# One order of events for the front of a graph layer: units beside transposes, and the maxima of three heads beside the projection

## The chip, the cores and the metric

One core of a Trainium2 chip runs the whole program. The metric is the device time of one execution in microseconds (us), the median of several runs.

## The reference, cut to what matters

A graph attention layer over 1250 nodes stands at the front. `x` is normalised row by row and projected; each of four heads of 512 columns gives two scores per node; per destination node the greatest score over its edges is wanted before the softmax.

```python
h = (x @ W).reshape(N, H, C)
al_s = jnp.einsum('nhc,hc->nh', h, a_src)
al_d = jnp.einsum('nhc,hc->nh', h, a_dst)
e = jax.nn.leaky_relu(al_s[src] + al_d[dst], NEG_SLOPE)
m = jax.ops.segment_max(e, dst, num_segments=N)
ex = jnp.exp(e - m[dst])
...
```

41,250 edges (40,000 and one loop per node) come as lists `src`, `dst`. A second such layer with one head of 768 columns follows, then self-attention and a mixture of experts, which the change leaves as they are.

## The kernel before, in words

The program is written engine by engine, in stages ("blocks"); each engine runs its own list in order, and semaphores tie the lists together. At a stage's end all engines meet. Line numbers are those of the kernel before.

`count_and_project` (L620) is the first stage. Three jobs run in it.

- **The count.** `EdgeCount` turns the edge lists into a matrix `CT` of edge counts (source by destination). 64 groups of five tiles of 125 edges: ScalarE makes five one-hots of the keys (`act_keys`, L409, tile `e_iota` in), GpSimd or, for every fourth group, VectorE the one-hots of the sources (L390, L397), TensorE multiplies them (`pe_group`, L590), and VectorE adds the window that comes out into `CT` (`dve_piece`, L484 and L487). Four groups may be under way. `dve_end` closes the count and adds the loops (L558).
- **The input.** `x` is loaded whole (L82), its statistics are taken on VectorE (L777, L781), it is normalised there (L769), turned by TensorE in 18 "turns" of up to four 128x128 transposes (L834), and split into a high and a low float16 part by ScalarE (L725) and VectorE (L764).
- **The projection.** W comes head by head (`load_head`, L616), is scaled and split by ScalarE (L719) and VectorE (L757). 40 "units" (head, tile of 128 rows) of 18 products each (L74 to L76) fill one of four banks; ScalarE copies the high part (L748), VectorE takes two reductions with the attention vectors (L816) and the low part (L819).

The order is written out by hand: seven groups of the count, all 18 turns with a group after every third, then the 40 units, of which the first 26 have two groups ahead of them; ScalarE makes the one-hots for unit n+1 before it copies unit n.

`edge_maxima` (L866) is the next stage, once for four heads ("m1") and later for the second layer's one head ("m2"). It turns the scores into rows (L950), spreads each row over all partitions by a product with a selector (L960, ScalarE copies it, L1011), makes a mask from `CT` (ScalarE L996, in m2 VectorE L917), turns the mask tile by tile (ten 128x128 transposes, L975), lets ScalarE copy it from PSUM to SBUF while it scales it (L1026, L1027), and takes for each tile and head one reduction over 1280 columns on VectorE (L932): 40 in m1, 10 in m2. A few steps (L938 to L943), ten transposes (L979) and copies (L1031) make the offsets that the aggregation behind it starts with (L1090).

Of the kernel before, what the change touches and what calls it, by code (L numbers as in the profile page):

```python
# [24 lines left out]
P = 128  # L25
N = 1250
# [262 lines left out]
class EdgeCount:  # L289
# [12 lines left out]
    def __init__(self, nc, s, scope, parts_space, key_space, src_space):  # L302
# [22 lines left out]
        self.iota_i = sb("iota_i", [P, KEYS + 1], I32)  # L325
        self.iota = sb("iota", [P, KEYS + 1], F16)
        self.upper = sb("upper", [P, 2, KEYS], F32)
        self.loaded = sem("loaded")
        self.iota_ready = sem("iota_ready")
        self.dve_order = sem("dve_order")  # L330
# [47 lines left out]
    def pool_begin(self, pool):  # L378
        pool.iota(self.iota_i[:, :], pattern=[[1, KEYS + 1]], base=0, channel_multiplier=0).then_inc(self.iota_ready, 1)
        pool.wait_ge(self.keys_made, 1)  # L380
# [4 lines left out]
    def pool_sources(self, pool, g):  # L385
        if g >= self.SLOTS:

            pool.wait_ge(self.group_used, g - self.SLOTS + 1)
# [4 lines left out]
    def dve_sources(self, dve, g):  # L393
        if g >= self.SLOTS:

            dve.wait_ge(self.group_used, g - self.SLOTS + 1)
# [15 lines left out]
    def dve_begin(self, dve):  # L412
# [3 lines left out]
        dve.tensor_copy(s.sel[:, :, :], s.ident[0:8, 0:8].unsqueeze(2).to_broadcast([8, 8, P]))  # L416
        self.link(dve, dve.memset(extent[:, :], 0.0))
        dve.wait_ge(self.iota_ready, 1)
        dve.tensor_copy(self.iota[:, :], self.iota_i[:, :])
# [48 lines left out]
        dve.tensor_scalar(key, key, -1.0, 0.5, ALU.mult, ALU.add).then_inc(self.keys_made, 1)  # L468

    def dve_piece(self, dve, g):  # L470

        if g == 0:
            dve.wait_ge(self.windows_ready, 3)
            dve.wait_ge(self.keys_made, 1)
        column = dve.value_load(self.window_i[0:1, g:g + 1, 0], min_val=0, max_val=N - 1)
# [144 lines left out]
def count_and_project(nc, s, x_dram, xt, weights, att_src, att_dst, h_hi, h_lo, attention):  # L620
# [11 lines left out]
    FIRST_GROUPS = 12  # L632
    GROUPS_A_UNIT = 2
    COUNT_UNITS = (GROUPS_E - FIRST_GROUPS) // GROUPS_A_UNIT
    SPLIT_AT = 5
    turns = [(c, g) for g in range(3) for c in range(DC)]
    width = [512, 512, NPAD - 1024]
    assert COUNT_UNITS < (heads - 1) * NT
    with ExitStack() as scope:
# [7 lines left out]
        split_w = x[:, :, :].rearrange("p t d -> p (t d)").bitcast(F16)[:, 0:4 * kc * cols].rearrange(  # L647
            "p (i a k n) -> p i a k n", i=2, a=2, k=kc)
# [5 lines left out]
        def w_lo(j):  # L654
# [3 lines left out]
        product = x[:, :, :].rearrange("p t d -> p (t d)")[:, 2 * kc * cols:2 * (kc + 1) * cols].rearrange(  # L658
            "p (i n) -> p i n", i=2)
# [6 lines left out]
        x_loaded = sem("x_loaded")  # L666
# [6 lines left out]
        turned = sem("turned")  # L673
        x_hi_ready = sem("x_hi_ready")
        x_lo_ready = sem("x_lo_ready")
        w_hi_ready = sem("w_hi_ready")
        w_lo_ready = sem("w_lo_ready")
        summed = sem("summed")
        hi_ready = sem("hi_ready")
        lo_ready = sem("lo_ready")  # L680
        block = scope.enter_context(nc.Block())

        def groups_of(n):

            first = FIRST_GROUPS + n * GROUPS_A_UNIT
            return range(first, first + GROUPS_A_UNIT) if n < COUNT_UNITS else ()

        @block.sync
        def _(sp):
            count.load(sp)  # L690
            sp.wait_ge(pads_zeroed, 1)
            load_nodes(sp, x, x_dram, x_loaded)
            for j in range(heads):
# [3 lines left out]
                load_head(sp, w32, weights, j, cols, w_loaded)  # L697
                if j >= 2:

                    sp.wait_ge(lo_ready, NT * (j - 1))  # L700
# [5 lines left out]
        def _(pool):  # L706
            count.pool_begin(pool)
            for g in range(GROUPS_E):
# [4 lines left out]
        def _(act):  # L713
            def split(j):
                act.wait_ge(w_loaded, 16 * (j + 1))
                if j >= 3:

                    act.wait_ge(summed, NT * (j - 1))
                act.activation(w_hi(j), w32[:, :, :], ACT.Copy, scale=WSCALE).then_inc(w_hi_ready, 1)  # L719

            def high(n):
                c, g = turns[n]
                w = width[g]
                act.wait_ge(turned, n + 1)
                act.activation(xt_hi[:, c, g * 512:g * 512 + w], s.ps[n % 4][:, 0:w], ACT.Copy).then_inc(x_hi_ready, 1)  # L725

            for g in range(4):
# [3 lines left out]
            split(0)  # L731
            for g in range(4, 7):
                count.act_keys(act, g)
            for n in range(len(turns)):
                high(n)
                if n % 3 == 2 and 7 + n // 3 < FIRST_GROUPS:
                    count.act_keys(act, 7 + n // 3)
            for g in groups_of(0):
                count.act_keys(act, g)
            for n in range(heads * NT):  # L740
                j, t = divmod(n, NT)
                for g in groups_of(n + 1):
                    count.act_keys(act, g)
                act.wait_ge(summed, n + 1)
                if n == (heads - 1) * NT:

                    act.wait_ge(count.counted, 1)
                act.activation(h_hi[:, t, j * cols:(j + 1) * cols], s.ps[n % 4][:, 0:cols], ACT.Copy,  # L748
                               scale=1 / WSCALE).then_inc(hi_ready, 1)
                if t == SPLIT_AT and j + 1 < heads:  # L750
                    split(j + 1)

        @block.vector
        def _(dve):
# [5 lines left out]
            def low(n):  # L760
                c, g = turns[n]
                w = width[g]
                dve.wait_ge(x_hi_ready, n + 1)
                dve.tensor_tensor(xt_lo[:, c, g * 512:g * 512 + w], s.ps[n % 4][:, 0:w],  # L764
                                  xt_hi[:, c, g * 512:g * 512 + w], ALU.subtract).then_inc(x_lo_ready, 1)

# [2160 lines left out]
```

## Time and profile before

| | us |
|---|---|
| median of 3 runs | 2188.51 (2188.41 to 2189.61) |
| the profiled execution | 2190.95 |
| its span | 2189.2 |
| TensorE busy | 1761.3 (80%) |
| VectorE busy | 1304.8 (60%) |
| ScalarE busy | 1113.9 (51%) |
| GpSimd busy | 646.0 (30%) |
| m1, the stage of the maxima of four heads, from 273.3 to | 362.4 |

The span is one execution taken by the hardware profiler; busy is the time in which an engine worked on instructions. The page's chain of what ended last explains only the end of the program, so the front is read by its stages: how busy each engine is in a stretch, what its idle time waited for, and TensorE's granted clock, 1.00 for 2.4 GHz and 0.50 for 1.2 GHz.

### The profile page before, as it was taken

The numbers are of one execution on the slowest core, as the hardware profiler recorded it, in microseconds if no ns is written. First come the engines' busy times: TensorE is split into PE (matmuls) and PEld (weight loads), VectorE is DVE, ScalarE is ACT, GpSimd is POOL, SyncE is SP. The second block draws the span as 40 slices with busy tenths as digits, with TensorE's granted clock in tenths as the row PEclk, the third lists the DMA queues.
The fourth block names the chain that finished last, engine by engine and source line by source line (L and its number), as shares of the span: only waits on it lengthen the run. The fifth ranks groups of instructions, "written<-read, shape, count | busy, mean of one in ns | idle before, by whom it ended". The sixth has DMA issues, their size and how long they took to land. (4 is left out here: it accounts for less than half of the span.)

```text
span 2189.2 us, 31569 instructions
## 1 busy us (share of the span) xinstructions
PE 1761.3 (80%) x11538; PEld 986.8 (45%) x11539; DVE 1304.8 (60%) x2268; ACT 1113.9 (51%) x2007; POOL 646.0 (30%) x725
## 2 busy tenths in 40 slices
PE   4899952999997899579649898989899974348992
PEld 2455421555554466345325444445454442325661
DVE  8577557877774311386356768676857545636324
ACT  4888143877773200364414666666666912435430
POOL 6696000533341000042201424242424502420003
PEclk9799955999999899589779999999999987569996
DMA  3011000011001611031240000000000012178436
GB/s 120 34 39 40 1 0 22 12 34 34 32 32 62 209 40 34 1 107 44 95 134 23 23 1 23 1 22 1 8 1 1 1 44 80 45 270 284 156 110 232
DMA packets 78568, 134.26 MB, mean 61 GB/s; under 512 B 10598, under 2 KB 49766, under 8 KB 78416
## 3 DMA queue, kind: packets, MB, share of 16 engines
q1 hardware_dynamic: 72432, 105.84, 14.3%
q0 software_dynamic: 5984, 26.39, 3.6%
q8 instruction: 96, 1.57, 0.3%
q14 instruction: 56, 0.46, 0.1%
HBM read 85.37 MB, written 46.83 MB: 60 GB/s over the span
## 5 line engine op out<-in xcount | busy, mean ns | idle before, releaser
L1947 POOL TENSOR_TENSOR a_p_lo<-a_work,a_p_hi 128x416 f16<-128x416 f32 (+3 forms) x220 | 216.7, 1009 | 437.4 <-ACT a_p_hi L2013 437.4
L1140 POOL TENSOR_TENSOR x<-g_work,g_p_hi 128x416 f16<-128x416 f32 (+1 forms) x120 | 122.3, 1039 | 336.1 <-ACT g_p_hi L1134 335.3
L2059 DVE TENSOR_REDUCE a_maxima<-bank 128x1 f32<-128x418 f32 (+3 forms) x360 | 196.0, 586 | 28.4 <-PE bank L2148 25.5
L2004 ACT ACTIVATE a_work<-bank 128x416 f32<-128x416 f32 (+2 forms) x360 | 165.8, 513 | 51.6 <-PE bank L2170 50.6
L390 POOL TENSOR_SCALAR h_hi<-e_iota,e_table 125x128 f16<-125x128 f16 x240 | 157.6, 675 | 46.0 <-PE bank L590 26.3
L2013 ACT ACTIVATE a_p_hi<-a_work 128x832 f16<-128x832 f32 (+2 forms) x180 | 161.6, 898 | 5.2
L74 PE MATMUL bank<-g_p_hi,h_hi 128*128 128x416 f16 (+1 forms) x480 | 163.6, 341 | 0.0
L76 PE MATMUL bank<-g_p_hi,h_lo 128*128 128x416 f16 (+1 forms) x480 | 163.1, 340 | 0.0
L75 PE MATMUL bank<-x,h_hi 128*128 128x416 f16 (+1 forms) x480 | 163.1, 340 | 0.0
L2148 PE MATMUL bank<-a_k,a_q 128*128 128x418 f16 (+3 forms) x360 | 110.8, 354 | 54.8 <-DVE a_k L2047 27.4
L409 ACT ACTIVATE h_lo<-e_iota,e_table 125x241 f16<-125x241 f16 x320 | 126.9, 488 | 18.9 <-DVE e_table L468 18.9
L2169 PE MATMUL bank<-a_q,a_k 128*128 128x416 f16 (+2 forms) x360 | 125.1, 347 | 8.4 <-DVE a_q L2063 8.4
L74 PE MATMUL bank<-p_w_hi,p_x_hi 128*128 128x384 f16 (+1 forms) x320 | 105.5, 330 | 23.5 <-DMA p_x_lo<-hidden_lo 23.5
L2170 PE MATMUL bank<-a_q,a_k 128*128 128x416 f16 (+2 forms) x360 | 123.9, 344 | 0.0
L75 PE MATMUL bank<-p_w_lo,p_x_hi 128*128 128x384 f16 (+1 forms) x320 | 105.4, 329 | 0.0
L76 PE MATMUL bank<-p_w_hi,p_x_lo 128*128 128x384 f16 (+1 forms) x320 | 105.3, 329 | 0.0
L1873 DVE TENSOR_TENSOR a_p_lo<-a_work,a_p_hi 128x832 f16<-128x832 f32 (+1 forms) x70 | 72.0, 1029 | 42.0 <-ACT a_p_hi L2013 41.7
L932 DVE CUSTOM_DVE_ANT_0 m_shifted<-m_mask,x 128x1280 f32<-128x1280 bf16 (+1 forms) x50 | 74.6, 1492 | 34.3 <-ACT m_mask L1027 21.7
L2148 PEld LDWEIGHTS bank<-a_k,a_q 128*128 128x128 f16 (+1 forms) x360 | 35.6, 101 | 131.2 <-DVE a_maxima L2059 71.1
L1122 DVE SCALAR_TENSOR_TENSOR g_work<-g_work,CT 128x832 f32<-128x832 f32 (+3 forms) x85 | 89.9, 1058 | 2.0 <-ACT g_work L1116 1.3
L1134 ACT ACTIVATE g_p_hi<-g_work 128x832 f16<-128x832 f32 (+3 forms) x85 | 69.0, 814 | 41.6 <-PE bank L76 30.2
L2643 POOL DMA_INDIRECT arena<-slot_out,slot_of x20 | 21.0, 1048 | 221.1 <-DMA slot_out<-x_y 215.3
(355 smaller groups left out, 4743.3 us busy)
## 6 DMA issues: line engine op xcount, KB each, us to landing
x_w<-in_L_ffn_W SPq DMA_DIRECT2D x48, 384.0 KB, 4.1
slot_rows<-a_stack SPq DMA_DIRECT2D x2, 5184.0 KB, 23.7
x_row<-slot_rows SPq DMA_DIRECT2D x27, 384.0 KB, 3.9
slot_out<-x_y SPq DMA_DIRECT2D x27, 384.0 KB, 2.4
x<-in_x SPq DMA_DIRECT2D x2, 3456.0 KB
qkv_w<-in_L_ffn_Wqkv SPq DMA_DIRECT2D x18, 384.0 KB, 3.4
p_w<-in_L_gnn_W SPq DMA_DIRECT2D x4, 1536.0 KB, 6.8
w<-in_L_gnn_W SPq DMA_DIRECT2D x16, 384.0 KB, 5.7
```

The costliest lines, as they stand in the source:

```text
L74: pe.matmul(out, lhs_hi, rhs_hi, start=first, stop=False)
L75: pe.matmul(out, lhs_hi, rhs_lo, start=False, stop=False)
L76: return pe.matmul(out, lhs_lo, rhs_hi, start=False, stop=last)
L390: pool.tensor_scalar(self.src_slots(g)[:, j, :], self.iota[0:TILE_E, 0:P], self.table[0:TILE_E, g, 1, j:j + 1], None, ALU.is_equal).then_i ...
L409: act.activation(self.key_slot(g * GROUP + j), self.iota[0:TILE_E, :], ACT.Sign, bias=self.table[0:TILE_E, g, 0, j:j + 1]).then_inc(self.k ...
L1947: ins = pool.tensor_tensor(p_lo[0:r, n % RING, hd, 0:w], work[0:r, n % RING, hd, 0:w], p_hi[0:r, n % RING, hd, 0:w], ALU.subtract)
L2004: ins = act.activation(work[0:r, n % RING, hd, 0:w], s.ps[2 * (n % 2) + hd][0:r, 0:w], ACT.Exp, scale=scale)
L2013: act.activation(p_hi[0:r, n % RING, :, 0:w], work[0:r, n % RING, :, 0:w], ACT.Copy).then_inc(hi_ready, 1)
L2059: ins = dve.tensor_reduce(maxima[0:rows(t), hd * NT + t, g:g + 1], bank[0:rows(t), 0:w], AX.X, ALU.max)
L2148: ins = pe.matmul(bank[0:rows(t), 0:w], q1[:, i % 2, hd, t * P:t * P + rows(t)], k1[:, i % 2, hd, at:at + w], start=True, stop=True)
L2169: pe.matmul(out, k1[:, i % 2, hd, keys], q1[:, i % 2, hd, at:at + w], start=True, stop=False)
L2170: ins = pe.matmul(out, k2[:, i % 2, hd, keys], q2[:, i % 2, hd, at:at + w], start=False, stop=True)
```

## The change

The first stage gets one list of 58 "events", turns and units, and every engine walks it: six turns, then units 0 to 7 with two turns behind units 0, 1, 2, 4, 5 and 6, then the other 32 units. Four groups of the count lead; an even turn carries one group, a unit two, until they are used up at unit 25. W's first head is loaded ahead of `x`, which comes in four pieces; GpSimd makes W's low part for head 0 from a copy that ScalarE scales in place; ScalarE casts the iota; some small VectorE work is moved.

From the event after the count, jobs of `edge_maxima` stand behind units: behind unit (2,7) the rows of heads 0 and 1 and their six spreads, behind the next four units masks of 3, 3, 2 and 2 tiles with two reductions each, behind (3,2) rows and spreads of head 2, behind (3,3) to (3,7) two tiles each with one reduction. A mask is now 1e30 where there is no edge and VectorE reads it from PSUM: the copies by ScalarE (L1026, L1027) are gone, in m1 and m2 too. `edge_maxima` is left with one head in m1.

```diff
+    LEAD_GROUPS = 4
+    SPLIT_AT = (8, 5, 5)
...
+    events = [("turn", n) for n in range(DC)]
+    for t in range(8):
+        events.append(unit_of(0, t))
+        first = DC + 2 * (t if t < 3 else t - 1)
+        if t != 3 and first < len(turns):
+            events += [("turn", n) for n in range(first, min(first + 2, len(turns)))]
+    events += [unit_of(*divmod(n, NT)) for n in range(8, heads * NT)]
...
+        take = 2 if event[0] == "unit" else 1 - event[1] % 2
+        groups[e], waiting = waiting[0:take], waiting[take:]
+    counted_at = 1 + max(e for e in range(len(events)) if groups[e])
...
+    maxima[e] = row_jobs(0, 2) + spread_jobs(0, 0, 2) + spread_jobs(1, 0, 2)
+    plan = [mask_jobs(0, 2, tiles) for tiles in (range(0, 3), range(3, 6), range(6, 8), range(8, 10))]
+    plan += [row_jobs(2, 1) + spread_jobs(2, 2, 1)]
+    plan += [mask_jobs(2, 1, tiles) for tiles in (range(0, 2), range(2, 4), range(4, 6), range(6, 8), range(8, 10))]
...
         @block.gpsimd
...
+            pool.wait_ge(w_scaled, 1)
+            for k in range(kc):
+                ins = pool.tensor_tensor(w_lo(0)[:, k, :], w32[:, k, :], w_hi(0)[:, k, :], ALU.subtract)
...
         @block.scalar
...
+            def make_mask(m):
+
+                _, first, k, t = jobs[m]
...
+                act.activation(mask_t[:, masks_to(m) % 2, :, 0:rows(t)], s.CT[:, :, t * P:t * P + rows(t)], ACT.Relu,
+                               scale=NO_EDGE, bias=barrier[:, 0:1]).then_inc(mask_made, 1)
...
+            for e in range(len(events)):
+                if e + 1 < len(events):
+                    for g in groups[e + 1]:
+                        count.act_keys(act, g)
+                event(e)
+                for job in maxima[e]:
+                    m = number[job]
+                    if job[0] == "mask":
+                        make_mask(m)
+                    else:
+                        copy_row(m)
...
         @block.vector
...
+                    ins = dve.tensor_tensor_reduce(out=junk[0:r, 0:N], in0=spread_of[j][0:r, 0:N],
+                                                   in1=job_banks(m).bitcast(BF16)[0:r, 0:N], scale=1.0,
+                                                   scalar=NO_EDGE * 2, op0=ALU.subtract, op1=ALU.max,
+                                                   accum_out=greatest[0:r, t, j:j + 1])
...
         @block.tensor
...
+                if m >= 2:
+
+                    if kinds[m - 2] == "mask":
+                        pe.wait_ge(mask_done, masks_to(m - 2))
+                    else:
+                        pe.wait_ge(row_copied, copies_to(m - 2))
...
+            for e in range(len(events)):
+                for g in groups[e]:
+                    count.pe_group(pe, g)
...
+                event(e)
+                for job in maxima[e]:
+                    maxima_job(number[job])
...
-            edge_maxima(nc, s, "m1", HEADS, attention, source02, offsets)
+            edge_maxima(nc, s, "m1", HEADS - 1, HEADS, attention, source02, greatest, barrier, offsets)
```

ScalarE's list around the first units, before (L409 the one-hots of the count, five per group; L725 the copy of a turn; L748 the copy of a unit):

```order
L725 ACTIVATE xt_hi<-bank 128x256 x3
L409 ACTIVATE h_lo<-e_iota,e_table 125x241 x5
L725 ACTIVATE xt_hi<-bank 128x256 x3
L409 ACTIVATE h_lo<-e_iota,e_table 125x241 x20
L748 ACTIVATE h_hi<-bank 128x512
L409 ACTIVATE h_lo<-e_iota,e_table 125x241 x10
L748 ACTIVATE h_hi<-bank 128x512
```

The same place now (L413 the one-hots, L803 a turn's copy, L812 a unit's copy), units (0,1) and (0,2):

```order
L812 ACTIVATE h_hi<-bank 128x512
L803 ACTIVATE xt_hi<-bank 128x512
L413 ACTIVATE h_lo<-e_iota,e_table 125x241 x10
L803 ACTIVATE xt_hi<-bank 128x512
L413 ACTIVATE h_lo<-e_iota,e_table 125x241 x5
L812 ACTIVATE h_hi<-bank 128x512
```

The ten one-hots of the next unit stand behind the copy of a turn, and no longer right behind the copy of a unit.

ScalarE's list in the last head's units, now (L826 makes a mask):

```order
L812 ACTIVATE h_hi<-bank 128x512
L826 ACTIVATE e_table<-CT,barrier 128x1280 x2
L812 ACTIVATE h_hi<-bank 128x512
L826 ACTIVATE e_table<-CT,barrier 128x1280 x2
L812 ACTIVATE h_hi<-bank 128x512
```

and TensorE's beside it (L1018 turns two masks; L74 to L76 are a unit's products):

```order
L74 MATMUL bank<-x,xt_hi 128x512
L75 MATMUL bank<-x,xt_hi 128x512
L76 MATMUL bank<-x,xt_lo 128x512
L1018 MATMUL bank<-ident_bf,e_table 128x128 x20
L74 MATMUL bank<-x,xt_hi 128x512
```

Before, only L748 stood between two units there, and no L975 between their products. GpSimd's list now begins its one-hots (L392) behind six subtractions (L781):

```order
L380 IOTA e_upper 128x241
L777 MEMSET x 32x768
L781 TENSOR_TENSOR h_lo<-p_w,h_hi 128x512 x6
L392 TENSOR_SCALAR h_hi<-e_iota,e_table 125x128 x240
L675 UNCONDITIONAL_BRANCH
```

The subtractions were one instruction of VectorE before (L757, for head 0).

## Rows read from the trace of the kernel before

**Rows 1.** Stretches: length, busy by engine (instructions), TensorE's clock, DMA share, GB/s.

```profile
core 0: us, PE busy (x) PEld busy (x) DVE busy (x) ACT busy (x) POOL busy (x), PEclk, DMA share, GB/s
...
78.00:216.30 138.30, 132.86 (x720) 71.59 (x719) 101.39 (x241) 116.28 (x277) 113.55 (x178) 0.96 0.10 32
216.30:273.30 57.00, 54.36 (x252) 24.46 (x250) 34.09 (x90) 11.61 (x16) 0.00 (x0) 1.00 0.00 1
273.30:362.40 89.10, 35.01 (x144) 19.41 (x145) 60.91 (x87) 33.19 (x43) 0.00 (x0) 0.50 0.00 0
```

**Rows 2.** Timeline, a unit in the count: start, length, engine, instruction [idle before].

```profile
201.34 1.20 PE L590 MATMUL bank<-h_lo,h_hi 125*128 125x241 f16 x10
...
206.27 1.20 PE L590 MATMUL bank<-h_lo,h_hi 125*128 125x241 f16 x10
206.47 0.60 ACT L748 ACTIVATE h_hi<-bank 128x512 f16<-128x512 f32 x1 [0.46 <-PE bank L76]
206.96 3.96 ACT L409 ACTIVATE h_lo<-e_iota,e_table 125x241 f16<-125x241 f16 x10
...
207.30 0.38 PE L74 MATMUL bank<-x,xt_hi 128*128 128x512 f16 x1
```

**Rows 3.** Timeline of VectorE in m1: reductions, and the last one.

```profile
303.60 1.49 DVE L932 CUSTOM_DVE_ANT_0 m_shifted<-m_mask,x 128x1280 f32<-128x1280 bf16 x1
...
305.13 1.49 DVE L932 CUSTOM_DVE_ANT_0 m_shifted<-m_mask,x 128x1280 f32<-128x1280 bf16 x1
...
355.98 1.49 DVE L932 CUSTOM_DVE_ANT_0 m_shifted<-m_mask,x 98x1280 f32<-98x1280 bf16 x1
```

**Rows 4.** Stretches, columns as in rows 1: the loads at the start.

```profile
0.00:20.00 20.00, 5.46 (x17) 3.42 (x18) 13.51 (x43) 1.28 (x1) 1.04 (x7) 1.00 0.81 277
```

**Rows 5.** Timeline, the start: one-hots, W's high part, normalising, first transposes.

```profile
22.41 33.40 POOL L390 TENSOR_SCALAR h_hi<-e_iota,e_table 125x128 f16<-125x128 f16 x45 [19.77 <-DVE e_table L468]
...
32.79 2.75 ACT L719 ACTIVATE h_hi<-p_w 128x3072 f16<-128x3072 f32 x1
...
37.30 2.76 DVE L769 TENSOR_SCALAR x<-x,p_moments,p_inverse 128x768 f32<-128x768 f32 x4
...
41.97 2.77 PE L834 MATMUL bank<-ident,x 128*128 128x128 f32 x12
```

**Rows 6.** Groups of GpSimd, 363 to 500 us: count | busy, mean ns | idle before.

```profile
L1140 POOL TENSOR_TENSOR x<-g_work,g_p_hi 128x416 f16<-128x416 f32 x35 | 35.8, 1042 | 46.6 <-ACT g_p_hi L1134 46.3
```

**Rows 7.** Timeline of TensorE: later transposes, the first unit's first product, what follows it.

```profile
47.48 0.60 PE L834 MATMUL bank<-ident,x 128*128 128x128 f32 x4
...
78.00 0.63 PE L74 MATMUL bank<-h_hi,xt_hi 128*128 128x512 f16 x1
...
84.03 1.20 PE L590 MATMUL bank<-h_lo,h_hi 125*128 125x241 f16 x10
```

**Rows 8.** Stretches of TensorE alone: length, busy (instructions), clock, DMA share, GB/s.

```profile
114.00:116.00 2.00, 0.36 (x3) 1.00 0.01 4
116.00:118.00 2.00, 0.92 (x5) 0.62 0.62 126
...
302.00:340.00 38.00, 7.47 (x60) 0.50 0.00 1
```

**Rows 9.** Timeline, the end of the count: the loops are added.

```profile
223.11 1.87 DVE L558 TENSOR_TENSOR CT<-CT,ident 128x128 uint16<-128x128 uint16 x9
```

**Rows 10.** Timeline of m1: nine spreads, two tiles' masks turned, a mask of two tiles.

```profile
283.02 13.56 PE L960 MATMUL bank<-m_att_rows,sel 8*128 8x512 f32 x18
...
299.37 2.50 PE L975 MATMUL bank<-ident_bf,m_mask_t 128*128 128x128 bf16 x20 [1.61 <-ACT m_mask_t L996]
...
301.84 2.43 ACT L996 ACTIVATE m_mask_t<-CT,ones 128x2560 bf16<-128x2560 uint16 x1
```

**Rows 11.** Timeline of VectorE in m2: first reduction, a mask, last reduction.

```profile
901.33 1.49 DVE L932 CUSTOM_DVE_ANT_0 m_shifted<-m_mask,x 128x1280 f32<-128x1280 bf16 x1 [9.06 <-ACT m_mask L1027]
...
904.74 0.83 DVE L917 TENSOR_SCALAR m_mask_t<-CT 128x2560 bf16<-128x2560 uint16 x1
...
918.98 1.49 DVE L932 CUSTOM_DVE_ANT_0 m_shifted<-m_mask,x 98x1280 f32<-98x1280 bf16 x1 [0.26 <-DVE m_greatest L932]
```

More of the change, by code:

```diff
@@ L727, in _, with event @@
-            for g in range(4):
+            def event(e):
+                kind, *what = events[e]
+                act.wait_ge(product_done, e + 1)
+                if kind == "turn":
+                    c, g = turns[what[0]]
+                    w = width[g]
+                    act.activation(xt_hi[:, c, g * 512:g * 512 + w], bank(e)[:, 0:w], ACT.Copy).then_inc(hi_copied, 1)
+                    return
+                j, t = what
+                if (j, t) == (1, 4):
+                    act.wait_ge(event_done, at[unit_of(0, NT - 1)] + 1)
+                if (j, t) == (heads - 1, 0):
+                    act.wait_ge(count.counted, 1)
+                act.activation(h_hi[:, t, j * cols:(j + 1) * cols], bank(e)[:, 0:cols], ACT.Copy,
+                               scale=1 / WSCALE).then_inc(hi_copied, 1)
+                if j + 1 < heads and t == SPLIT_AT[j]:
+                    split(j + 1)
@@ L730, in _ @@
             act.activation(deviation[:, :], variance[:, :], ACT.Sqrt).then_inc(deviation_ready, 1)
-            split(0)
-            for g in range(4, 7):
+            for g in groups[0]:
                 count.act_keys(act, g)
[L734 to L751, printed above, removed]
+            for e in range(len(events)):
[9 more added lines that the diff above has]
+                        copy_row(m)
         @block.vector
@@ L788, in _ @@
             dve.reciprocal(inverse[:, :], deviation[:, :]).then_inc(dve_step, 1)
[L789 removed]
+            dve.wait_ge(dve_step, 4)
             normalize(0, 4)
[L791 to L801 removed]
@@ L838, in _, with event @@
-            count.pe_begin(pe)
-            for g in range(7):
-                count.pe_group(pe, g)
-            for n in range(len(turns)):
-                turn(n)
-                if n % 3 == 2 and 7 + n // 3 < FIRST_GROUPS:
-                    count.pe_group(pe, 7 + n // 3)
-            for n in range(heads * NT):
-                j, t = divmod(n, NT)
-                for g in groups_of(n):
-                    count.pe_group(pe, g)
-                if n == COUNT_UNITS:
-                    count.pe_end(pe)
+            def event(e):
+                kind, *what = events[e]
+                if e >= 4:
+                    pe.wait_ge(event_done, e - 3)
+                if kind == "turn":
+                    c, g = turns[what[0]]
+                    pe.wait_ge(normed, min(4 * g + 4, NT))
+                    for t in range(4 * g, min(4 * g + 4, NT)):
+                        ins = pe.transpose(bank(e)[:, (t % 4) * P:(t % 4 + 1) * P], x[:, t, c * P:(c + 1) * P],
+                                           s.ident[:, :])
+                    ins.then_inc(product_done, 1)
+                    return
+                j, t = what
@@ new lines, in _, with edge_maxima @@
+            count.pe_begin(pe)
+            for g in range(LEAD_GROUPS):
+                count.pe_group(pe, g)
+            for e in range(len(events)):
+                for g in groups[e]:
+                    count.pe_group(pe, g)
+                if e == counted_at:
+                    count.pe_end(pe)
+                event(e)
+                for job in maxima[e]:
+                    maxima_job(number[job])
+def edge_maxima(nc, s, tag, first, heads, attention, source02, greatest, barrier, offsets, offsets_b=None):
@@ L900, in edge_maxima @@
         act_masks = heads > 1
-        spreads = [(j, g) for j in range(heads) for g in range(3)]
+        assert first == heads - 1
         block = scope.enter_context(nc.Block())
@@ L921, in _ @@
                 make_mask(0)
-            dve.memset(greatest[:, :, :], 0.0)
+            dve.memset(greatest[:, :, first:heads], 0.0)
             dve.memset(rest[:, :, :], 0.0)
```

383 lines of the change are left out of this document (227 added, 156 removed).

## The prediction

> **What bounds the kernel now.** I read the stages first, by busy time in five stretches of the front, then what each stage waits for. While edges are still counted beside the projection, TensorE is busy 132.9 of 138.3 us; in the rest of the projection 54.4 of 57.0 [rows 1]. Both are TensorE's. A unit with two groups of the count comes every 4.93 us, of which the groups take 1.03 (the 18 products of the unit the other 3.9), and ScalarE makes the ten one-hots of the next one (3.96 us) while TensorE multiplies [rows 2]. The stage of the maxima behind it takes 89.1 us, in which VectorE is busy 60.9 and TensorE runs at its lower clock [rows 1]; its pace is one reduction every 1.53 us, forty times [rows 3]. The change lets thirty of those forty run beside the projection, so the question is whether the projection takes them without growing as much. I count in marks of the profiled execution: first transposes of the input at 41.97, first unit at 78.00, unit 26 (the first without count groups) at 216.3, end of the projection at 273.3, next stage at 362.4.
>
> **Part 1, to the first transposes.** W is now loaded ahead of x. The loads moved 277 GB/s over the first 20 us [rows 4]; the 1.9 MB up to W's end take 6.8 us at that, from 2.2 on, and some 2.3 more to land as the small loads took: 11.3. ScalarE then passes twice over W, 2.75 us each [rows 5]: 16.8. GpSimd's six subtractions of 128x512 are its new work. The nearest row is a subtraction of 128x416 at 1.04 us [rows 6], 1.28 by size, 7.7 together: 24.5. They stand ahead of GpSimd's one-hots on its queue. One-hots began at 22.41 before and take 33.40/45 = 0.74 each [rows 5]; fifteen (three groups) now end at 35.6. With TensorE's last product, a piece, the reciprocal and four normalisations (2.76, from 37.30 [rows 5]) the first transposes come at 39.8 instead of 41.97: -2.2. That VectorE starts some 2 us earlier (its two copies and the memset are moved) is not gained, since GpSimd is late next. If W lands 3 us later, all of this is lost.
>
> **Part 2, to unit 26.** Six turns with four groups in ScalarE's line (4 x 1.96 us of one-hots, 6 copies of 0.49 [rows 2]) and about 1.2 us of TensorE's answer three times: 14.4, so the first unit starts at 54.2, not 78.0. Then come six blocks of a unit and two turns. The order on ScalarE decides them: the ten one-hots for the next unit stand behind the copy of the first turn, and that turn stands behind the unit on TensorE. So after a unit: a group and a turn (0.52 + 0.46 at the higher clock), 0.2 to ScalarE, a copy 0.49, ten one-hots 3.92, 0.25 to TensorE: 5.84 us in which TensorE does one microsecond of work, and no unit covers ScalarE as it does in [rows 2]. With a unit of 3.88 a block is 9.7; with a unit that begins at the lower clock, 6.03 as the first unit took [rows 7], 11.9; all at the lower clock 14.5. From 114 to 118 us TensorE worked 1.28 of 4 us, and the clock fell on the way [rows 8]; these pauses are alike, so I take 11.8: 70.8. Two units without turns take 5 each. Unit 8 starts at 135.0. Eighteen units at 4.93 and 1 us for splits (two are now in this stretch, one before; the first lies beside another unit): unit 26 at 224.7, against 216.3. The early start is given back: +8.4 here.
>
> **Part 3, the rest of the projection.** The count's end on VectorE (9 additions to 225.0 [rows 9]) comes 8.8 us after unit 26 starts; the splits leave that as it was, and nothing of the maxima can begin before.
> - Three turned rows and six spreads behind unit 27. Nine spreads took 13.56 us [rows 10]; six: 9.0. Rows with their copies 1.2. With the 8.8: 19.0.
> - An event with masks: TensorE finishes the unit, ScalarE copies it (0.2 + 0.49 [rows 2]) and only then makes the mask, half of a 2.43 us one [rows 10], so TensorE waits 2.0 us each time; a tile's ten transposes take 1.25 at the lower clock (2.50/20 [rows 10]), about 0.63 at the higher (an estimate, half of it); the second mask comes 1.2 after the first. Two tiles of one head: 3.88 + 2.0 + 0.63 + 0.6 + 0.63 = 7.7, or 6.03 + 2.0 + 1.25 + 1.25 = 10.5 when the unit begins low. I take 9.1, the middle: TensorE works two thirds of such an event, against the third in [rows 8], but pauses in every one. Five of these: 45.5.
> - Two events with three tiles of two heads: the third tile waits for the bank of the first, that is for two reductions (3.1 [rows 3], and about 0.4 to hand over twice). The spreads leave the clock low: 6.03 + 2.0 + 1.25 + 3.5 + 1.25 = 14.0. Two: 28.0. Two events with two tiles: 9.1 each, 18.2 (their reductions, 6.6, and VectorE's share of the unit, 1.8, fit).
> - Rows and spreads of head 2 with their unit: between 8.1 and 13.5, taken 10.8.
> - Two last units 7.8 and VectorE's tail 2.6: 10.4.
> Sum 19.0 + 45.5 + 28.0 + 18.2 + 10.8 + 10.4 = 131.9, against 57.0. The projection ends at 356.6: +83.3 with part 2.
>
> **Part 4, the maxima that are left.** One head: transposes of the rows 2.3, three spreads 4.5 [rows 10], a tile's transposes 1.25 and 0.3; then ten reductions at 1.53, and from the last one's end 5.0 to the next stage (357.4 [rows 3] to 362.4). 8.4 + 15.3 + 5.0 = 28.7 instead of 89.1: -60.4. VectorE now reads the mask from PSUM; no row has that form, and the unit's products read PSUM at the pace of reductions of that size. If each took half as long again, +8. ScalarE's two copies of each mask are gone; it was hidden, and costs nothing.
>
> **Part 5, the second layer's maxima.** First reduction at 901.33, last at 918.98, 1.96 apart [rows 11], with ScalarE's copies between. Without: 1.53, and three times 0.83 for VectorE's own mask [rows 11]: 16.3 instead of 17.65, and 2.6 less ahead of the first. Between 0 and -5; taken -3.9.
>
> **Sum.** 83.3 - 60.4 - 3.9 = +19.0 on the profiled execution's 2190.95 us (span 2189.2). The median of the runs, 2188.51, is 2.4 lower; I add to that: **2207.5 us**.
>
> **A rule against it.** Twelve of x's transposes took 2.77 us at 41.97, four 0.60 at 47.48 [rows 5, 7]: after the twelve TensorE ran them faster. The page TensorE: Matmul & The Clock Gate, PE-mode transpose, of the Trainium skill says that transposes do not count as busy for the clock. By that rule every pause of part 3 would be wholly idle. The trace's transposes of float32 speak against it; of bfloat16 ones, 302 to 340 us stay low [rows 8], but those are 7.5 us of work in 38.
>
> **The rivals.**
> 1. **The clock stays high**, and it is faster. Place: the six blocks and the nine mask events. Blocks of 9.7 save 12.6. Part 3 becomes 16.5 + 38.5 + 21.6 + 15.4 + 8.1 + 10.4 = 110.5, another 21.4: -15.1 in all, 2173.4. It decides from about 55% of those stretches at the higher clock. For it: TensorE works over 60% of each event. Against: it fell in [rows 8], and a unit that begins low stays so for ten of its 18 products (78.00 to 84.03 is 10 x 0.43 + 8 x 0.215 [rows 7]).
> 2. **The clock stays low through part 3.** Units of 7.7: mask events 12.2 (five 61.0, two 24.4), 15.7 twice, 15.1, 10.4 and 19.0: 161.3, 2236.8. This is what the rule on transposes would give. For it: 0.50 all through the old stage [rows 1].
> 3. **The blocks couple better** than my chain, so that ScalarE's own work (3 x 1.96 + 3 x 0.49 = 7.4) sets them: -26, 2181. It is what the change would have to do. Against: the order on the queues.
> 4. **Reductions from PSUM are slower** by half: 30 in part 3 (partly beside units) and 20 later: about +25, 2232.
>
> **How the numbers follow.** The forecast, alternating clock, 0.60 (2193 to 2222 by the choices of 9.1, 11.8 and W's landing); rival 1 0.16, rival 2 0.10, rival 3 0.07, rival 4 0.07. Range 2176 to 2227: it takes half of rivals 1 and 3 and leaves out the ends. A measurement can tell about 0.2%, 4.4 us, from no change. Faster: rivals 1 and 3, 0.2; within 0.2%: 0.08, a high clock in part 3 alone with my blocks; slower 0.72.
>
> **What would show it.** In the changed profile: first unit near 54, unit 8 near 135, unit 26 near 225, the projection's end near 356, the next stage near 385. TensorE idle 2 us before each tile-0 mask, released by ScalarE's mask; about 5 us between a unit and the next in the six blocks, released by ScalarE's one-hots; granted clock between the two levels there. If the clock reads 1.00 in the mask events, or units 0 to 7 are 8 us apart, I am wrong.

## The result, and the profile of the changed kernel

The changed kernel takes 2208.78 us (median of five runs, 2204.87 to 2212.68) against 2189.61 us: ratio 1.0084, 95% interval 1.0066 to 1.0102. It is slower, by 18 us; 2207.5 was forecast. Its profiled execution took 2210.5 us, span 2208.5. Timed again with the last experiments, both kernels gave 1.0084 once more (1.0070 to 1.0098).

The stretches of the front, which answer to [rows 1]:

```profile
core 0: us, PE busy (x) PEld busy (x) DVE busy (x) ACT busy (x) POOL busy (x), PEclk, DMA share, GB/s
41.76:56.42 14.66, 12.80 (x44) 6.83 (x45) 10.09 (x20) 11.80 (x29) 13.99 (x22) 1.00 0.01 2
56.42:129.70 73.28, 64.44 (x291) 30.04 (x292) 42.48 (x100) 51.72 (x129) 48.78 (x80) 0.91 0.00 1
129.70:219.80 90.10, 88.98 (x492) 47.57 (x490) 73.48 (x170) 78.51 (x184) 73.86 (x115) 1.00 0.15 48
...
244.24:270.88 26.64, 17.25 (x96) 8.83 (x96) 21.41 (x34) 8.69 (x8) 0.00 (x0) 0.74 0.00 1
270.88:286.41 15.53, 10.69 (x78) 5.92 (x79) 13.63 (x23) 5.95 (x6) 0.00 (x0) 1.00 0.00 1
286.41:301.11 14.70, 12.54 (x34) 4.63 (x31) 3.83 (x9) 3.49 (x7) 0.00 (x0) 0.65 0.00 0
301.11:344.60 43.49, 31.39 (x191) 16.73 (x192) 24.22 (x45) 15.24 (x16) 0.00 (x0) 0.88 0.00 1
```

The input's turns begin at 41.76, the first unit at 56.42 (78.00 before), unit 8 at 129.69, unit 26 at 219.8 (216.3 before): 21.6 us of head start are gone when the count ends. The lower four lines run from the copy of unit (2,8) to that of (3,8): the three-tile events, those of two tiles, the rows and spreads of head 2, the events of one head. In these 100.4 us ten units are multiplied, 38.8 us of work at the 3.88 of a dense unit.

One of the six blocks, in the timeline (start, length, engine, instruction [idle before]):

```profile
62.70 0.60 ACT L812 ACTIVATE h_hi<-bank 128x512 f16<-128x512 f32 x1 [5.21 <-PE bank L76]
63.01 1.04 PE L976 MATMUL bank<-ident,x 128*128 128x128 f32 x8
63.65 0.60 ACT L803 ACTIVATE xt_hi<-bank 128x512 f16<-128x512 f32 x1 [0.36 <-PE bank L976]
64.15 3.96 ACT L413 ACTIVATE h_lo<-e_iota,e_table 125x241 f16<-125x241 f16 x10
...
68.01 0.57 ACT L803 ACTIVATE xt_hi<-bank 128x512 f16<-128x512 f32 x1
68.34 0.63 PE L74 MATMUL bank<-h_hi,xt_hi 128*128 128x512 f16 x1
```

ScalarE idles 5.21 us while TensorE multiplies the unit, then makes the ten one-hots of the next unit while TensorE has little to do; from the unit's last product (its successor on TensorE, the group, starts at 62.49) to the next unit 5.85 us pass; the prediction's chain had 5.84. Behind the last three blocks, whose turns are half as wide (four transposes, not eight), 5.4 pass.

A mask event of three tiles:

```profile
244.24 0.60 ACT L812 ACTIVATE h_hi<-bank 128x512 f16<-128x512 f32 x1 [5.19 <-PE bank L76]
244.73 3.85 ACT L826 ACTIVATE e_table<-CT,barrier 128x1280 bf16<-128x1280 uint16 x3
...
246.23 0.72 PE L1018 MATMUL bank<-ident_bf,e_table 128*128 128x128 bf16 x10 [2.03 <-ACT e_table L826]
247.43 1.46 DVE L920 CUSTOM_DVE_ANT_0 x<-p_w,bank 128x1250 f32<-128x1250 f32 x1 [0.54 <-DVE h_lo L900]
247.48 0.72 PE L1018 MATMUL bank<-ident_bf,e_table 128*128 128x128 bf16 x10 [0.53 <-ACT e_table L826]
...
250.51 1.25 PE L1018 MATMUL bank<-ident_bf,e_table 128*128 128x128 bf16 x10 [2.32 <-DVEq L926]
...
251.55 0.63 PE L74 MATMUL bank<-x,xt_hi 128*128 128x512 f16 x1
...
255.39 0.41 PE L74 MATMUL bank<-x,xt_hi 128*128 128x512 f16 x1
```

TensorE waits 2.03 us for ScalarE's first mask and 2.32 for a bank that VectorE's reductions hold; then the unit begins at the lower clock (0.63 us a product, one started every 0.43) and reaches the higher one after nine products (0.38, one every 0.22). TensorE's longest waits in these events (what waits, for what: us in total, times, longest; DVEq is VectorE's own queue, which frees a bank):

```profile
PE bank L1018 <- ACT e_table L826: 22.0, 17, 2.0
PE bank L1018 <- DVEq L926: 4.3, 2, 2.3
PE bank L1007 <- DVEq L926: 1.7, 1, 1.7
```

What is left of the old stage, one reduction per tile, and the next stage's first product, 18.2 us later than before:

```profile
361.26 1.46 DVE L1101 CUSTOM_DVE_ANT_0 m_shifted<-x,bank 128x1250 f32<-128x1250 f32 x1 [0.17 <-DVE greatest L1101]
362.90 1.46 DVE L1101 CUSTOM_DVE_ANT_0 m_shifted<-x,bank 128x1250 f32<-128x1250 f32 x1 [0.17 <-DVE greatest L1101]
...
380.66 5.89 PE L1229 MATMUL bank<-offsets,sel 8*128 8x418 f32 x8 [1.67 <-PEq L1043]
```

### The profile page after: what moved, and what is told of

Read it like the earlier page. It is cut to its first block and busy times, and to the rows that moved or that the text cites. A ratio compares the mean times of both kernels' runs of the same rounds, so it can differ in the third digit from the quotient of the medians.

```text
span 2208.5 us, 32027 instructions
## 1 busy us (share of the span) xinstructions
PE 1800.1 (82%) x11758; PEld 1001.9 (45%) x11759; DVE 1302.8 (59%) x2268; ACT 1117.4 (51%) x1995; POOL 653.2 (30%) x732
## 5 line engine op out<-in xcount | busy, mean ns | idle before, releaser
L74 PE MATMUL bank<-g_p_hi,h_hi 128*128 128x416 f16 (+1 forms) x480 | 163.6, 341 | 0.0
L76 PE MATMUL bank<-g_p_hi,h_lo 128*128 128x416 f16 (+1 forms) x480 | 163.1, 340 | 0.0
L392 POOL TENSOR_SCALAR h_hi<-e_iota,e_table 125x128 f16<-125x128 f16 x240 | 153.3, 658 | 28.8 <-PE bank L593 28.8
L413 ACT ACTIVATE h_lo<-e_iota,e_table 125x241 f16<-125x241 f16 x320 | 127.3, 488 | 5.4 <-DVE e_table L469 5.4
L74 PE MATMUL bank<-p_w_hi,p_x_hi 128*128 128x384 f16 (+1 forms) x320 | 105.1, 329 | 21.8 <-DMA p_x_lo<-hidden_lo 21.8
L76 PE MATMUL bank<-p_w_hi,p_x_lo 128*128 128x384 f16 (+1 forms) x320 | 105.1, 328 | 0.0
L1279 POOL TENSOR_TENSOR g_p_lo<-g_work,g_p_hi 128x256 f16<-128x256 f32 (+1 forms) x50 | 40.8, 843 | 148.0 <-ACT g_p_hi L1273 148.0
```

What stands on the lines that cost most here:

```text
L74: pe.matmul(out, lhs_hi, rhs_hi, start=first, stop=False)
L76: return pe.matmul(out, lhs_lo, rhs_hi, start=False, stop=last)
L392: pool.tensor_scalar(self.src_slots(g)[:, j, :], self.iota[0:TILE_E, 0:P], self.table[0:TILE_E, g, 1, j:j + 1], None, ALU.is_equal).then_i ...
L413: act.activation(self.key_slot(g * GROUP + j), self.iota[0:TILE_E, :], ACT.Sign, bias=self.table[0:TILE_E, g, 0, j:j + 1]).then_inc(self.k ...
L1279: ins = pool.tensor_tensor(self.lo[:, u % 2, k + i, 0:w], work[:, i, :], self.hi[:, u % 2, k + i, 0:w], ALU.subtract)
```

## Experiments

Edits are to the changed kernel and are cut to what matters; 8 goes on from 5, and 9 from 8. Ratios are to the kernel before, in runs on the same chip. Differences to the changed kernel (2208.78 us) are between medians of different sessions, so a few us of them mean little; where one is small, the trace decides.

**1. Masks ahead of the copy.**

```diff
+                ahead = [job for job in maxima[e] if job[0] == "mask"][0:2]
...
+                for job in ahead:
+                    make_mask(number[job])
                 event(e)
```

> ScalarE makes the first two masks of an event before it copies that event's unit. Theory: the change pays for its masks because TensorE stands still behind every unit until ScalarE has copied the unit and made a mask (2.03 us idle in each of the nine mask events of the changed kernel, released by the mask), and then begins the next unit at its lower clock. Without the wait the five events of one head should take about 5.2 us instead of 7.65 to 9.55, the two of three tiles about 11.5 instead of 13.3 (VectorE: six reductions of 1.53 and 1.9 for the unit), the other two stay near 8: 16 to 22 us less, 2187 to 2193 us in all, and no idle time of TensorE released by a mask. Rival A: the banks decide, that is VectorE's reductions; then the wait only changes its releaser and the run gains under 5 us. Rival B: the clock stays low whatever the wait; then units still take 6 us in these events and the gain is 9 times 2 less what the slow units take, under 10 us.

Measured: 2189.05 us, ratio 0.9993 (0.9980 to 1.0006), 20 us less than the changed kernel and within the range. The next stage begins at 364.51, 16 us earlier. The events of one head took 5.0 to 5.7 us, and TensorE waits no longer for ScalarE:

```profile
301.50:328.44 26.94, 25.73 (x191) 14.34 (x189) 23.60 (x44) 13.04 (x14) 0.00 (x0) 1.00 0.01 2
```

```profile
PE bank L1023 <- DVEq L931: 13.9, 8, 4.7
PE bank L1012 <- DVEq L931: 1.9, 1, 1.9
```

26.9 us instead of 43.5, at the higher clock throughout. The three-tile events did not move (13.1 and 13.4, not 11.5): the third tile waits 4.69 us for VectorE, and the next unit stands behind it. Of the two events with two tiles of two heads one fell to 5.0 us and the next rose to 10.2, with waits of 0.8 and 2.5 us for the banks; together they saved only 0.3. So the theory holds for the events of one head, and rival A, the banks, for those of two.

**2. One-hots ahead of the copy.**

```diff
-                if e + 1 < len(events):
-                    for g in groups[e + 1]:
+                last = e + 1
+                if events[e][0] == "unit":
+                    while last + 1 < len(events) and events[last][0] == "turn":
+                        last += 1
+                for f in range(made, min(last + 1, len(events))):
+                    for g in groups[f]:
                         count.act_keys(act, g)
+                made = max(made, last + 1)
```

> ScalarE makes all one-hots up to the next unit before it copies a unit, so that the ten for the next unit no longer stand behind the copy of a turn. Theory: the six blocks of a unit and two turns take 10 to 11 us each because of that order. With it mended ScalarE's own work bounds them, 15 one-hots at 0.39 and three copies, 7.4 us: units 0 to 8 take some 56 us instead of 73.3, the run 14 to 18 us less (2191 to 2195 us). Rival A: GpSimd's one-hots (a group took 2.92 to 3.7 us, 2.25 groups of a block are its own) or VectorE's pieces bound the block: 8.5 to 9.5 us, 6 to 10 us less. Rival B: the lower clock after the pauses sets the block; then a block stays above 9.5 and the gain is under 5 us.

Measured: 2185.66 us, 0.9976 (0.9964 to 0.9987), 23 us less, where 14 to 18 were forecast. From the copy of unit (0,0) to that of (0,8) 49.7 us pass instead of 71.1; 4.6 to 7.7 us lie between two copies, and the clock no longer falls:

```profile
56.00:107.15 51.15, 48.50 (x287) 28.44 (x288) 39.86 (x97) 50.04 (x129) 45.20 (x75) 1.00 0.00 1
```

ScalarE is busy 50.0 of 51.2 us: it is the bound now. This is what rival 3 of the prediction said the change would have to do; only the order on ScalarE's queue kept it from that.

**3. The same maxima behind the projection.**

```diff
-    maxima[e] = row_jobs(0, 2) + spread_jobs(0, 0, 2) + spread_jobs(1, 0, 2)
+    maxima[-1] = row_jobs(0, 2) + spread_jobs(0, 0, 2) + spread_jobs(1, 0, 2)
...
-        maxima[min(place, len(events) - 1)] += jobs
+        maxima[-1] += jobs
```

> The rows, spreads and masks of the three heads stand behind the last unit instead of beside the second half of the projection; nothing else is changed. Theory: the projection grew by as much as the maxima take alone: units 26 to 39 would take 57 us again (ending near 277), then 3 us for rows, 9 for six spreads, 1.5 for the first tile, ten tiles of two reductions at 3.3 us, 3 for the rows and spreads of head 2, ten reductions at 1.7: the stage ends near 344 instead of 351, and the run is 3 to 12 us faster, 2197 to 2206 us. Rival: putting them beside the units hides some of them, as was meant; then the run is slower by 10 us or more, above 2219 us. A third case, the same within 3 us, would say that the overlap gives back exactly what it costs.

Measured: 2203.08 us, 1.0062 (1.0042 to 1.0083), 5.7 us less than the changed kernel and within the range. That interval overlaps the changed kernel's, so the medians alone do not settle it; in the trace the next stage begins at 372.60 and not at 380.66, 8.1 us earlier.

```profile
218.84:272.82 53.98, 53.98 (x252) 24.52 (x251) 32.17 (x85) 10.61 (x15) 0.00 (x0) 1.00 0.00 1
272.82:343.38 70.56, 39.45 (x239) 25.52 (x237) 45.87 (x65) 34.08 (x36) 0.00 (x0) 0.54 0.00 1
343.38:372.58 29.20, 21.24 (x126) 14.12 (x127) 15.57 (x27) 15.57 (x14) 0.00 (x0) 0.50 0.00 1
```

The projection is dense again, and three heads take 70.6 us behind it. Beside it they had made it grow by 74.3 (131.3 against 57.0). As ordered, the overlap hides nothing. In two stages the four heads take 99.8 us, against 89.1 in one [rows 1]; the two kernels also differ in how the masks are made and read, so the 10.7 between them is not the price of the second start alone.

**4. The clock held.**

```diff
                 event(e)
+                if maxima[e] and maxima[e][0][0] == "mask":
+                    j, t = events[e][1:]
+                    pe.wait_ge(event_done, e - 2)
+                    for k in range(9):
+                        pe.matmul(bank(e + 1)[:, 0:cols], xt_hi[:, k % kc, t * P:(t + 1) * P], w_hi(j)[:, k % kc, :],
+                                  start=True, stop=True)
```

> Behind every unit that has masks TensorE multiplies nine products of 128x512 more, whose result is overwritten, while it waits for ScalarE's first mask; the output is the same. Theory: the clock falls because TensorE pauses. With the pause filled by 1.94 us of products the next units start at the higher clock: the one-head events, 7.65 to 9.55 us, should all take about 7.7, the three-tile events lose about 1 us each: 4 to 8 us less, 2201 to 2205 us, and the granted clock from 300 to 344 us reads 0.95 or more instead of 0.84. Rival: the transposes of the masks let the clock fall, not the pause; then nothing changes, or the run is up to 3 us slower because the added products delay the transposes. In both cases 2 us behind each unit remain lost.

Measured: 2195.72 us, 1.0017 (1.0001 to 1.0033), 13 us less, more than forecast. In the trace the next stage begins at 371.92, 8.7 us earlier; the rest lies in the stages behind, which vary from one execution to the next (experiment 6).

```profile
245.34:269.61 24.27, 17.67 (x115) 9.08 (x114) 21.36 (x34) 8.70 (x9) 0.00 (x0) 0.93 0.00 1
269.61:285.13 15.52, 14.54 (x96) 7.48 (x95) 13.68 (x25) 5.95 (x6) 0.00 (x0) 1.00 0.00 1
285.13:296.68 11.55, 9.44 (x35) 3.77 (x33) 3.83 (x9) 3.42 (x7) 0.00 (x0) 0.85 0.00 0
296.68:335.85 39.17, 36.33 (x236) 18.55 (x235) 24.22 (x45) 15.23 (x15) 0.00 (x0) 1.00 0.00 1
```

All one-head events take 7.88 or 7.65. The transposes are all still there, and with the pause filled (here) or gone (experiment 1) the clock reads 1.00: it is not the transposes alone that lower it. A pause of 2.03 us did not lower it each time either: in the changed kernel it read 1.00 from 270.88 to 286.41. The lower clock cost 4.3 us in the one-head events, 2.4 in the three-tile ones and 3.2 at the rows and spreads of head 2; the forecast had left out the last. The standing still itself costs the other 12 of the one-head events (39.2 against 26.9 in experiment 1).

**5. Both orders, two tiles an event.**

The edits of experiments 1 and 2 are in it too, and:

```diff
-    plan = [mask_jobs(0, 2, tiles) for tiles in (range(0, 3), range(3, 6), range(6, 8), range(8, 10))]
-    plan += [row_jobs(2, 1) + spread_jobs(2, 2, 1)]
+    plan = [mask_jobs(0, 2, range(t, t + 2)) for t in range(0, NT, 2)]
+    plan[3] += row_jobs(2, 1) + spread_jobs(2, 2, 1)
```

> Both orders of the experiments before together (one-hots up to the next unit, and an event's first two masks, ahead of the copy of a unit), and no event with three tiles: five events of two tiles for heads 0 and 1, with rows and spreads of head 2 behind the fourth, then five of one head. Theory: VectorE is then the bound of the mask events, 1.9 us for a unit and 3.1 for a tile of two heads, 1.53 for a tile of one: five events of 8.2, some 5 us lost at the spreads of head 2, five events of 5.3. With unit (2,8) copied near 224 as with the one-hots ahead alone, the projection ends near 303 and the next stage begins near 332 instead of 380.7: 2150 to 2162 us, 28 to 40 us less than the kernel before. Rival: with both changes the two gains overlap, since the banks of the masks (two) hold TensorE back and the clock falls there again; then the mask events take as long as with the masks ahead alone (13 us for the first ones), the next stage begins near 350, and the run is 2168 to 2176 us.

Measured: 2168.54 us, 0.9913 (0.9894 to 0.9931). Better than either alone, but outside the theory's range and in the rival's, though not in its place: the first mask events took 5.0, 10.3 and 6.8 us, 7.4 in the mean, where the theory had 8.2 and the rival 13; then a new wait, again for the banks, put 25.5 us between the copies of units (3,1) and (3,2).

```profile
255.64 1.01 PE L1018 MATMUL bank<-ident,attention 128*1 128x128 f32 x4 [4.00 <-DVEq L937]
...
258.88 1.44 PE L1018 MATMUL bank<-ident,attention 128*1 128x128 f32 x6 [2.24 <-DVEq L937]
...
260.57 4.63 PE L1023 MATMUL bank<-offsets,sel 1*128 1x512 f32 x6 [0.25 <-ACT offsets L835]
...
272.89 0.69 DVE L907 CUSTOM_DVE_ANT_0 x<-bank,p_att 128x512 f32<-128x512 f32 x1 [14.12 <-ACT h_hi L812]
```

**6. The rest of the program.** The kernel before, profiled again, without an edit.

> The kernel before, unchanged, profiled a second time. Up to the end of the second layer's maxima the changed kernel was 12.6 us behind; from the experts' first row (906 us in the kernel before) to the end it took 289.2 us against 283.3, though the change touches nothing there, and in the four experiments 286.7 to 289.7. Theory A: that stretch varies from one execution to the next, and the kernel before was caught at its short end: it now reads 286 us or more. Theory B: the change makes it longer by some way of its own: it reads 283 to 284 us again.

Measured: 2191.87 us; the stretch (the experts' first row stands at 1905.9 us in the kernel before, not at 906) took 287.0 us, so it does vary (Theory A). With more profiles it is less plain, see experiment 10.

**7. GpSimd's subtractions later.**

```diff
-            pool.wait_ge(w_scaled, 1)
-            for k in range(kc):
...
             for g in range(GROUPS_E):
+                if g == 3:
+                    pool.wait_ge(w_scaled, 1)
+                    for k in range(kc):
```

> GpSimd makes its one-hots of the first three groups ahead of the six subtractions of W's low part, not behind them. Theory: the first transposes came at 41.76 us, 2 later than I had forecast, because VectorE's steps on the keys ran slower beside GpSimd's subtractions (1.32, 1.16 and 1.63 us for steps of 0.51, 0.34 and 0.62 us in the kernel before). With the subtractions behind, those steps take what they took before, the keys are ready near 20 us instead of 22.5, and the first transposes come at 38.5 to 40 us. Rival: it is the loads, which write at 278 GB/s in these 20 us, that slow VectorE down; then the steps stay as long and the first transposes come within 0.7 us of 41.8. A third outcome, transposes later than 42.5, would say that the subtractions, now late, hold up something else, the first unit least of all (56.4 us).

Measured: 2209.21 us in one run, like the changed kernel. In the changed kernel:

```profile
17.35 7.74 POOL L781 TENSOR_TENSOR h_lo<-p_w,h_hi 128x512 f16<-128x512 f32 x6 [13.90 <-ACT p_w L847]
...
20.01 1.32 DVE L466 SCALAR_TENSOR_TENSOR e_table<-e_table 125x320 f32<-125x320 f32 x1
21.36 1.16 DVE L469 TENSOR_SCALAR e_table<-e_table 125x320 f32<-125x320 f32 x1
22.43 1.63 DVE L470 COPY sel<-ident 8x1024 f32<-8x1024 f32 x1
```

With the subtractions later:

```profile
19.79 0.51 DVE L466 SCALAR_TENSOR_TENSOR e_table<-e_table 125x320 f32<-125x320 f32 x1
20.33 0.34 DVE L469 TENSOR_SCALAR e_table<-e_table 125x320 f32<-125x320 f32 x1
20.57 0.67 DVE L470 COPY sel<-ident 8x1024 f32<-8x1024 f32 x1
...
29.80 6.69 POOL L784 TENSOR_TENSOR h_lo<-p_w,h_hi 128x512 f16<-128x512 f32 x6
...
31.47 5.14 DVE L944 TENSOR_SCALAR p_variance<-p_moments 128x10 f32<-128x10 f32 x1
```

The steps that were slow are fast again, in the same microseconds of the loads: GpSimd slowed them, not the loads. But the forecast of 38.5 to 40 us failed: the block only moved to the variance, 5.14 us for a 128x10 step that takes 0.24 in the changed kernel, and the transposes came at 42.93.

**8. Rows behind the next unit.**

```diff
-    plan[3] += row_jobs(2, 1) + spread_jobs(2, 2, 1)
+    plan[4] = row_jobs(2, 1) + spread_jobs(2, 2, 1) + plan[4]
...
```

> As the two orders together, but the rows and spreads of head 2 stand behind the unit (3,2) that follows the fourth pair of tiles, ahead of the fifth pair, not behind the fourth pair itself; masks are made ahead there too. Theory: with both orders 25.5 us passed between the copies of units (3,1) and (3,2), because TensorE, in order, waited for VectorE's reductions to free both banks (4.00 and 2.24 us), then turned rows and spread them (7.6 us), and only then began the next unit (at the lower clock) while VectorE stood idle for 14.1 us. Behind the next unit that unit runs beside the reductions, and VectorE waits only some 5 us. The copy of the last unit, at 312.9, should come 12 to 15 us earlier and the next stage near 331: 2152 to 2159 us. Rival: the idle time only moves behind the fifth pair, whose masks now stand behind the spreads: then the gain is under 5 us, 2163 to 2169 us.

Measured: 2161.78 us, 0.9866 (0.9849 to 0.9883). The last unit's copy came at 301.94, 11 us earlier, and the next stage at 333.56, not near 331: the theory's mechanism, but 2.8 us above its range.

**9. W's low part back on VectorE.**

```diff
-            pool.wait_ge(w_scaled, 1)
-            for k in range(kc):
...
-            act.activation(w32[:, :, :], w32[:, :, :], ACT.Copy, scale=WSCALE).then_inc(w_scaled, 1)
...
+                if events[e] == ("turn", 4):
+                    split(0)
```

> As e8_rows_between, and W's low part for head 0 is taken back to VectorE, one instruction of 3.35 us behind the fourth turn, instead of GpSimd's six subtractions; ScalarE's second pass over W goes. Theory: GpSimd's subtractions hold up VectorE wherever they stand (at the keys in the changed kernel, at the variance in the run with the subtractions later). Without them the keys are ready at 20.6, the first transposes come near 38.9 instead of 41.8, and the first unit near 54: 2 to 3 us less than e8_rows_between in the marks of the trace, 2149 to 2157 us. Rival: VectorE has no room for 3.35 us beside six turns and the pieces of four groups (10.1 of 14.7 us busy there); then the transposes still come near 38.9, but the first unit stays at 56 or later and nothing is gained.

Measured: 2156.12 us, 0.9849 (0.9836 to 0.9863): 33 us under the kernel before and within the range. First transposes at 38.94, first unit at 53.74, both as forecast; the next stage at 328.93:

```profile
328.93 5.89 PE L1235 MATMUL bank<-offsets,sel 8*128 8x418 f32 x8 [1.67 <-PEq L1049]
```

That is 4.6 us earlier than in experiment 8. The two intervals overlap, so that the total is lower too rests on the trace more than on the medians.

**10. The changed kernel again.**

> The changed kernel, unchanged, timed and profiled once more. The front accounts for 12.6 us up to the end of the second layer's maxima, while the medians stand 19.2 us apart. Theory A: the rest is the spread of the attention and expert stages, which the change does not touch (283.3 and 287.0 us from the experts' first row to the end in two profiles of the kernel before): a second profile reads 285 to 288 us there and the ratio to the kernel before comes out lower, 1.005 to 1.0075. Theory B: those stages are longer after the change: the ratio stays at 1.008 or above and the stretch at 288 us or more.

Measured: 2208.54 us, ratio 1.0084; the stretch took 286.9 us, so neither theory holds whole. From the memset ahead of the second layer's aggregation to the end, the kernel before took 1252.1 and 1253.4 us, the changed one 1258.8 and 1257.7, the other eight 1255.0 to 1258.1. In the ten profiles with a changed front those stages are 2 to 7 us longer than in the two of the kernel before. What does it was not found.

## Why the prediction was right, point by point

Right in sign and in most of the mechanism; that the number came within 1.3 us is luck, since two errors nearly cancel. Of the profiled execution's +19.3 (span), +12.6 lie ahead of the second layer's aggregation, where the forecast had all its +19.0, and +6.7 in stages that it took as unchanged.

- **Part 1** was off by 2: the transposes came at 41.76, not 39.8. It named GpSimd as late and gave VectorE's early start away, but VectorE was late, held up by GpSimd (experiments 7 and 9). The step that failed is costing the subtractions by their own time alone. The bound that it set through GpSimd did not hold anything up either: the first fifteen one-hots came every 0.58 us, not 0.74, and TensorE's fifteenth product started at 33.95. From the start of VectorE's statistics to the transposes 17.6 us pass, with the subtractions (24.14 to 41.76) and without (21.33 to 38.94, experiment 9). ScalarE's passes over W ran from 11.78 to 17.2, as reckoned (11.3, 16.8). The Trainium skill, page SBUF — State Buffer, section Who interferes with whom, says that VectorE and GpSimd share a pair of ports under an exclusive lock; the rows of experiment 7 agree that one holds up the other (5.14 instead of 0.24 us). Part 1 had no term for that.
- **Part 2** had the mechanism and mis-sized one term: a block of 10.2 us (66.2 between the copies of units (0,0) and (0,7), less 4.9 without turns, by six), not 11.8. That is close to the 11.9 of a unit that begins low for ten products; in the trace four of the six did, for five to seven products, and two not at all. The first block and the third (length first, clock third from the end):

```profile
62.70:73.81 11.11, 9.57 (x43) 4.38 (x41) 5.56 (x13) 7.46 (x19) 5.84 (x10) 0.85 0.00 1
84.49:94.16 9.67, 8.03 (x43) 4.02 (x42) 6.32 (x14) 9.31 (x23) 5.76 (x10) 1.00 0.00 0
```

The half-wide turns of the last three gave some 0.4 us each besides. Six blocks with the two single units took 73.3 instead of 80.8. The rest held: 14.7 from transposes to the first unit (14.4), 90.1 from unit 8 to 26 (89.7). So +3.5 at unit 26 instead of +8.4.
- **Part 3**: 131.3 against 131.9. The wait is 2.03 us as forecast; a tile's transposes 0.72 or 1.25. The prediction counts an event from its unit's first product; cut like that, the trace has 18.8 us to the end of the first six spreads (19.0), 26.0 for the two three-tile events (28.0), 17.8 for the two of two tiles (18.2), 12.0 for the rows and spreads of head 2 with their unit (10.8), 46.2 for the five of one head (45.5) and 10.6 for the end (10.4). The fourth, from the first product of unit (3,2) to that of (3,3):

```profile
282.32 0.38 PE L74 MATMUL bank<-x,xt_hi 128*128 128x512 f16 x1
...
294.30 0.61 PE L74 MATMUL bank<-x,xt_hi 128*128 128x512 f16 x1
```

It lies within its bounds (8.1 to 13.5); a bank wait of 1.66 us in it was left out. The units begin low for none to thirteen products, so that the middle value of 9.1 fits the means (8.9 and 9.2) and hardly any single event.
- **Part 4**: from 351.1 to 380.66, 29.6 (28.7). Reductions from PSUM take 1.46 us for 1250 columns, in the same time per column as [rows 3]; but one per tile comes every 1.64, not 1.53: 0.17 us of idle time stands ahead of each, released by the reduction before it.
- **Part 5**: the first and the last reduction of m2, in the changed kernel:

```profile
915.63 1.46 DVE L1101 CUSTOM_DVE_ANT_0 m_shifted<-x,bank 128x1250 f32<-128x1250 f32 x1 [6.24 <-PE bank L1132]
...
931.72 1.46 DVE L1101 CUSTOM_DVE_ANT_0 m_shifted<-x,bank 98x1250 f32<-98x1250 f32 x1 [0.17 <-DVE greatest L1101]
```

16.1 us from one to the other instead of 17.65 [rows 11], and 2.8 less ahead of the first (6.24 for 9.06): -4.4 (-3.9). The stages between the first layer's maxima and m2 had taken back another 1.1, which was not forecast. So the 18.2 at the next stage become 12.6.
- **Not in the sum**: the 6.7 behind the second layer's maxima; part of it, some 4, recurs in every profile with a changed front (experiment 10) and stays open.

The rivals: 1 needed the higher clock in the blocks and the mask events. In the blocks it came true for the larger part (0.91 in the mean, blocks of 10.2 us where it had 9.7 and the forecast 11.8); the mask events read 0.74, 1.00 and 0.88, and part 3 took 131.3 us, not 110.5. That one pair of events read 1.00 is one of the prediction's own signs of being wrong; it was wrong there, and right over the rest. 2 needed the lower one, by the rule on transposes (the Trainium skill, TensorE: Matmul & The Clock Gate, PE-mode transpose): from 270.88 to 286.41, with pauses of 2.03 us and 40 transposes, it was 1.00. That excludes the outcome; how transposes count by themselves no run shows. 3 fell for this order and came true in experiment 2. 4 fell by the 1.46.

## What to carry to other kernels

Work moved beside a dense stage can cost as much as it hides when a hand-over on the way is not one step ahead: look at what stands between the end of a unit and the first instruction that the next engine needs, in the order of the queue that makes it. Here one reordering on ScalarE's queue, no instruction more or less, took the changed kernel from 1.0084 of the kernel before to 0.9976 (experiment 2), and another to 0.9993 (experiment 1); both, with smaller events, gave 0.9913 (experiment 5). And cost a stage split in two with both starts: the four heads took 10.7 us more in the two stages of experiment 3 than in the one before, though not all of it need be the second start.

## What was not expected of the hardware

VectorE's small steps stretch beside GpSimd's elementwise work of two inputs: 0.34 to 1.16 us, 0.67 to 1.63, 0.24 to 5.14, the last across more than four of the six subtractions. Not every step does: in the changed kernel three of 125x320 that read PSUM, from 17.92 us on, took the 0.48 to 0.49 us that they take without, beside the same subtractions, and in experiment 7 ten BATCH_NORM_AGGREGATE the 0.86 us that they take without.
